# Four of the sixteen convolution pairs of a quantized feed-forward block go from TensorE to ScalarE and VectorE

### Which function is being tuned?

```python
x = L0_attn_x                                   # [16, 2048, 1024]
xn = _layernorm(x)
s = _L0_attn_ref(xn, ...)                       # linear attention with decay
h = bit_linear(xn, w1)                          # [16, 2048, 4096], int8 rows, ternary weights
h = depthwise_conv1d(h.transpose(0, 2, 1), conv_w, conv_b)   # 3 taps along the sequence, padding 1
h = silu(h.transpose(0, 2, 1))
g = silu(bit_linear(h, w2))                     # rows of h are quantized again
return x + s * g
```

### What was edited?

Pairs 1, 5, 9 and 13 of every group are no longer convolved by matmuls. ScalarE writes middle tap times row plus bias to an fp32 tile (`center`), VectorE adds the left and the right tap in place, one chunk in each of the two following slots (`conv_v`), and ScalarE applies SiLU to the pair at once. The diagonal weights of these pairs are no longer built, and the two fp32 tiles lie in their place.

```diff
+V_PAIRS = [1, 5, 9, 13]
+T_PAIRS = [n for n in range(NP) if n not in V_PAIRS]
+T_CHUNKS = [2 * n + cc for n in T_PAIRS for cc in range(2)]
...
-    diag = sbuf("diag", [128, HC * 3, 128], F16)
+    diag = sbuf("diag", [128, len(T_CHUNKS) * 3, 128], F16)
+    yv = [sbuf("yv%d" % i, [128, 2, GT], F32) for i in range(2)]
...
         def cv(i, n):
+            if n in V_PAIRS:
+                return
+            j = T_PAIRS.index(n)
+            q = len(T_PAIRS) * i + j
...
-            if 16 * i + n >= 2:
-                t.wait_ge(S["sil"], 16 * i + n - 1)
+            if q >= 2:
+                t.wait_ge(S["sil"], 16 * ((q - 2) // len(T_PAIRS))
+                          + T_PAIRS[(q - 2) % len(T_PAIRS)] + 1)
             for cc in range(2):
                 for kk in range(3):
-                    mm = t.matmul(out=psCD[n % 2][:, cc * 256:(cc + 1) * 256],
-                                  lhsT=diag[:, (2 * n + cc) * 3 + kk, :],
+                    mm = t.matmul(out=psCD[q % 2][:, cc * 256:(cc + 1) * 256],
+                                  lhsT=diag[:, (2 * j + cc) * 3 + kk, :],
...
+        def conv_v(i, n, cc):
+            q = len(V_PAIRS) * i + V_PAIRS.index(n)
+            c = 2 * n + cc
+            y = yv[q % 2][:, cc, :]
+            if cc == 0:
+                v.wait_ge(S["yc"], q + 1)
+                v.wait_ge(S["rh"], min(i + 1, NG))
+                if i == 2:
+                    v.wait_ge(S["re2"], 1)
+                v.wait_ge(S["lh"], 8 * i + n // 2 + 1)
+            v.scalar_tensor_tensor(
+                out=y, in0=ring[i % 3][:, c, 0:GT], scalar=convw[:, 3 * c:3 * c + 1],
+                in1=y, op0=ALU.mult, op1=ALU.add).then_inc(S["yw"], 1)
+            v.wait_ge(S["yw"], 2 * q + cc + 1)
+            inst = v.scalar_tensor_tensor(
+                out=y, in0=ring[i % 3][:, c, 2:GT + 2],
+                scalar=convw[:, 3 * c + 2:3 * c + 3],
+                in1=y, op0=ALU.mult, op1=ALU.add)
+            if cc == 1:
+                inst.then_inc(S["yd"], 1)
...
                 if do_q:
                     quant_h(i_q, k_q, 1)
+                for cc in range(2):
+                    u = k0 - 1 - cc
+                    if 0 <= u < 16 * NG and u % 16 in V_PAIRS:
+                        conv_v(u // 16, u % 16, cc)
...
         def silu(i, n):
...
+            if n in V_PAIRS:
+                q = len(V_PAIRS) * i + V_PAIRS.index(n)
+                s.wait_ge(S["yd"], q + 1)
+                s.activation(out=ring[i % 3][:, 2 * n:2 * n + 2, 1:GT + 1],
+                             in_=yv[q % 2][:, :, :],
+                             func=AF.Silu).then_inc(S["sil"], 1)
+                return
...
+        def center(i, n):
+            q = len(V_PAIRS) * i + V_PAIRS.index(n)
+            s.wait_ge(S["hev"], 16 * i + n + 1)
...
+            for cc in range(2):
+                c = 2 * n + cc
+                inst = copy(yv[q % 2][:, cc, :], ring[i % 3][:, c, 1:GT + 1],
+                            scale=convw[:, 3 * c + 1:3 * c + 2],
+                            bias=convb[:, c:c + 1])
+            inst.then_inc(S["yc"], 1)
...
+                u = k - 16
+                if 0 <= u < 16 * NG and u % 16 in V_PAIRS:
+                    center(u // 16, u % 16)
                 u = k - 16 - LC
                 if 0 <= u < 16 * NG:
                     silu(u // 16, u % 16)
```

More of the change, by code:

```diff
@@ L107, in build_nc @@
     diag_at = top
-    diag = sbuf("diag", [128, HC * 3, 128], F16)
+    diag = sbuf("diag", [128, len(T_CHUNKS) * 3, 128], F16)
+    yv = [sbuf("yv%d" % i, [128, 2, GT], F32) for i in range(2)]
+    top += 8192 * 3 - (top - diag_at)
     w2q_at = top
@@ L169, in build_nc @@
     psE, psF, psG, psH = ps["E"], ps["F"], ps["G"], ps["H"]
-    names = ["const", "xl", "xr", "st",
+    names = ["yc", "yd", "yw", "const", "xl", "xr", "st",
              "vs", "cst", "sum1", "w1m", "w1q", "w2m", "w2q", "bn", "xq",
@@ L341, in cv @@
             if i == 0:
-                t.wait_ge(S["dg"], n // 2 + 1)
-            if 16 * i + n >= 2:
-                t.wait_ge(S["sil"], 16 * i + n - 1)
+                t.wait_ge(S["dg"], j // 2 + 1)
+            if q >= 2:
+                t.wait_ge(S["sil"], 16 * ((q - 2) // len(T_PAIRS))
+                          + T_PAIRS[(q - 2) % len(T_PAIRS)] + 1)
             for cc in range(2):
                 for kk in range(3):
-                    mm = t.matmul(out=psCD[n % 2][:, cc * 256:(cc + 1) * 256],
-                                  lhsT=diag[:, (2 * n + cc) * 3 + kk, :],
+                    mm = t.matmul(out=psCD[q % 2][:, cc * 256:(cc + 1) * 256],
+                                  lhsT=diag[:, (2 * j + cc) * 3 + kk, :],
                                   rhs=ring[i % 3][:, 2 * n + cc, kk:kk + GT],
@@ L757, in vector_program @@
                     quant_w(1, W2_ORDER[j])
+                k0 = 16 * (p - 1) + m
                 i_q = p - 2 if m >= 7 else p - 3
@@ L859, in silu @@
                 s.wait_ge(S["rh"], min(i + 2, NG))
-            s.wait_ge(S["pcv"], 16 * i + n + 1)
+            if n in V_PAIRS:
[5 more added lines that the diff above has]
+                return
+            q = len(T_PAIRS) * i + T_PAIRS.index(n)
+            s.wait_ge(S["pcv"], q + 1)
             for cc in range(2):
@@ L863, in silu @@
                     out=ring[i % 3][:, 2 * n + cc, 1:GT + 1],
-                    in_=psCD[n % 2][:, cc * 256:(cc + 1) * 256], func=AF.Silu,
+                    in_=psCD[q % 2][:, cc * 256:(cc + 1) * 256], func=AF.Silu,
                     bias=convb[:, 2 * n + cc:2 * n + cc + 1])
             inst.then_inc(S["sil"], 1)
+        def center(i, n):
+            q = len(V_PAIRS) * i + V_PAIRS.index(n)
+            s.wait_ge(S["hev"], 16 * i + n + 1)
+            if q == 0:
+                s.wait_ge(S["w1q"], 1 + W1_ORDER.index(8))
+                s.wait_ge(S["ws2"], 16)
+            if q >= 2:
+                s.wait_ge(S["sil"], 16 * ((q - 2) // len(V_PAIRS))
+                          + V_PAIRS[(q - 2) % len(V_PAIRS)] + 1)
+            for cc in range(2):
[4 more added lines that the diff above has]
+            inst.then_inc(S["yc"], 1)
         def magnitudes(i, b):
@@ L1032, in gpsimd_program @@
                     gp.wait_ge(S["ws2"], 7)
[L1033 to L1039, removed]
+                    for b in range(len(T_PAIRS) // 2):
+                        for n in T_PAIRS[2 * b:2 * b + 2]:
+                            j = T_PAIRS.index(n)
+                            inst = gp.tensor_tensor(
+                                out=diag[:, 6 * j:6 * j + 6, :],
+                                in0=eyef.ap().unsqueeze(1).broadcast_to([128, 6, 128]),
+                                in1=convw[:, 6 * n:6 * n + 6].unsqueeze(2
+                                    ).broadcast_to([128, 6, 128]),
+                                op=ALU.mult)
+                        inst.then_inc(S["dg"], 1)
                 if 1 <= p <= NG and m % 2 == 1:
```

### What did one profiled run look like?

One profiled execution on the slowest core, in us unless ns is written; L12 is line 12 of the kernel. 1 busy time (PEld: TensorE's weight loads), 2 busy tenths in 40 slices (PEclk: granted clock), 3 DMA queues, 4 the chain that ended last, 5 costly groups with the idle time before them and its releaser, 6 DMA issues.

```text
span 1340.2 us, 24902 instructions; the slowest of 8 cores (1330.3 to 1340.2 us)
## 1 busy us (share of the span) xinstructions
PE 1182.4 (88%) x8666; PEld 836.1 (62%) x8666; DVE 879.0 (66%) x1294; ACT 666.3 (50%) x1097; POOL 179.0 (13%) x381
## 2 busy tenths in 40 slices
PE   0236577689999999999999999999999999999997
PEld 0124366567777777777777777777777777776543
DVE  3878868874857575666657484857575755646664
ACT  1247788744554545454545454454545454433530
POOL 0001903020202020110201020202020200000000
PEclk9997799889999999999999999999999999999999
DMA  8826723401010101010101101010101000000102
GB/s 246 272 105 222 280 90 135 185 17 64 33 64 33 56 9 64 33 64 33 64 33 41 56 33 64 33 64 33 64 17 60 22 33 32 33 32 33 64 36 75
DMA packets 23449, 97.94 MB, mean 73 GB/s; under 512 B 2848, under 2 KB 5536, under 8 KB 17952
## 3 DMA queue, kind: packets, MB, share of 16 engines
q1 hardware_dynamic: 23328, 96.35, 20.9%
HBM read 79.56 MB, written 16.78 MB: 72 GB/s over the span
## 4 chain that ended last, share of the span: by engine, by line
PE 79%; DVE 8%; issue 4%; ACT 4%; DMA 3%; POOL 1%; SPq 1%; DVEq 0%; ACTq 0%; POOLq 0%
PE psE L361 16%; PE psF L361 16%; PE psA L328 16%; PE psB L328 15%; PE psC L347 6%; PE psD L347 6%; DVE sb_raw L527 1%; DMA sb_raw<-w2r 1%; DMA sb_raw<-w1r 1%; ACT sb_raw L811 1%; PE psH L313 1%; DVE sb_sums L598 1%; PE psG L313 1%; DVE sb_bst L549 1%; DVE sb_qs L687 1%
## 5 line engine op out<-in xcount | busy, mean ns | idle before, releaser
L361 PE MATMUL psE<-sb_w2q,sb_h 128*128 128x512 fp8e4 x1024 | 388.2, 379 | 7.5 <-ACT sb_g L900 4.2
L361 PE MATMUL psF<-sb_w2q,sb_h 128*128 128x512 fp8e4 x1024 | 388.2, 379 | 0.0
L328 PE MATMUL psA<-sb_xqT,sb_w1q 128*128 128x256 bf16 x2048 | 256.2, 281 | 22.2 <-DVE sb_w1q L527 18.6
L328 PE MATMUL psB<-sb_xqT,sb_w1q 128*128 128x256 bf16 x2048 | 253.5, 279 | 21.5 <-DVE sb_w1q L527 19.0
L328 PEld LDWEIGHTS psA<-sb_xqT,sb_w1q 128*128 128x128 fp8e4 x2048 | 205.1, 101 | 76.0 <-issue 24.9
L328 PEld LDWEIGHTS psB<-sb_xqT,sb_w1q 128*128 128x128 fp8e4 x2048 | 203.9, 100 | 74.1 <-issue 23.7
L862 ACT ACTIVATE sb_h<-psD,sb_convb 128x256 f16<-128x256 f32 x256 | 107.8, 474 | 232.6 <-PE psD L347 232.6
L862 ACT ACTIVATE sb_h<-psC,sb_convb 128x256 f16<-128x256 f32 x256 | 107.7, 474 | 215.6 <-PE psC L347 215.6
L640 DVE TENSOR_TENSOR sb_h<-psB,sb_scolb 128x512 f16<-128x512 f32 x128 | 88.5, 691 | 140.7 <-PE psB L328 140.7
L687 DVE TENSOR_TENSOR sb_qs<-sb_h,sb_rb 128x1024 f32<-128x1024 f16 x128 | 156.4, 1222 | 21.3 <-ACT sb_rb L811 12.6
L361 PEld LDWEIGHTS psE<-sb_w2q,sb_h 128*128 128x128 f16 x1024 | 100.4, 98 | 110.1 <-issue 13.9
(11 more groups left out here) (130 smaller groups left out, 1106.5 us busy)
## 6 DMA issues: line engine op xcount, KB each, us to landing
sb_raw<-w2r SPq DMA_DIRECT2D x26, 1024.0 KB, 6.2
sb_xin<-x SPq DMA_DIRECT2D x16, 1024.0 KB, 4.9
sb_raw<-w1r SPq DMA_DIRECT2D x16, 1024.0 KB, 16.7
sb_xres<-x SPq DMA_DIRECT2D x32, 512.0 KB, 4.0
out<-sb_g SPq DMA_DIRECT2D x32, 512.0 KB, 2.9
sb_basis_f<-basis SPq DMA_DIRECT2D x1, 512.0 KB, 8.6
sb_basisT_f<-basisT SPq DMA_DIRECT2D x1, 512.0 KB, 8.6
sb_coef_f<-qc SPq DMA_DIRECT2D x1, 128.0 KB, 3.1
```

What stands on the lines that cost most here:

```text
L328: mm = t.matmul(out=psAB[m % 2][:, cc * 256:(cc + 1) * 256], lhsT=w1q[:, 2 * m + cc, dk, :], rhs=xqT[p % 2][:, dk, :], start=(dk == 0), st ...
L361: mm = t.matmul(out=bank[:, 0:512], lhsT=ring[i % 3][:, c, 1 + tl * 128: 129 + tl * 128], rhs=w2q[:, c, o:o + 512], start=(c == 0), stop=( ...
```

### How long did it take before?

| | before |
|---|---|
| median of 3 runs | 1342.27 us |
| profiled execution | 1341.77 us, span 1340.2 us on its slowest core |
| busy share of the span | TensorE 88%, VectorE 66%, ScalarE 50%, GpSimd 13% |
| 201 to 268 us (67 us): busy TensorE, VectorE, ScalarE | 47.24, 55.16, 53.70 us |
| 660 to 725 us (65 us): busy TensorE, VectorE, ScalarE | 65.00, 42.99, 31.31 us |
| granted clock of TensorE, 335 us to 1200 us | 1.00 |
| chain that ended last | TensorE 79%, VectorE 8%, issue 4%, ScalarE 4%, DMA 3% |
| of it: second product, first product, convolution | 32%, 31%, 12% |

### What was expected?

The prediction took the kernel to be bound by TensorE where the change acts, with the start paced by quantization on VectorE and ScalarE. It summed 1342 - 37 + 17 + 4 = 1326 us, with a range of 1304 to 1348 us.

### What happened to the run time?

Change in run time: -1.3%.

The changed kernel takes 1325.6 us (median of 4 runs, 1325.36 to 1326.51 us) beside 1343.58 us of the kernel before (median of 4 runs, 1341.99 to 1345.51 us): a ratio of 0.9872, with a 95% interval of 0.986 to 0.9884. The forecast was 1326 us.

The account below looks back on a forecast made before the run.

Parts of the forecast that it names:

- 14 groups gain 2.6 us each, 37 us: Four convolution pairs leave TensorE per group; the first two groups fall in or near the start, so about 14 gain: 37 us.
- TensorE waits 1 to 1.5 us a group, which gives back 17 us: Before the second product, TensorE was to wait 1 to 1.5 us a group for quantized hidden rows, giving back 17 us.
- the eviction and the hidden rows with their 3 us to spare: VectorE results in its loaded stretch: the eviction has a second bank to spare, the hidden rows' quantization about 3 us.
- VectorE works without a pause from 698 to 722 us: VectorE was read as busy from 698 us until the eviction at 722.29; the change puts some 3.3 us into that stretch.
- The start loses 4 us: In the start, where quantization on VectorE and ScalarE sets the pace, the change was to cost 4 us.
- Prices: VectorE: two operations a chunk, nearest row 0.42 us, 1.1 us with the wait; ScalarE: two taps a pair, about 0.47 us each.
- The rival of the forecast: Fused mixed-type operations cost 0.6 us, VectorE lags over 5 us, TensorE waits 3.3 us a group; 1355 us; slower: chance 0.20.

### Why was the prediction right, and where it was not?

The forecast was 1326 us and the kernel took 1325.6. The main cause is what it named: in the steady phases (a phase is 16 slots, read here as the time between the residual additions of two groups) TensorE worked without a gap, and every convolution pair that leaves it takes 0.66 us off its stream. With the two taps on VectorE left out, a phase fell from 71.39 to 68.75 us, which is 4 x 0.66. With the matmuls put back by convolving a neighbouring pair twice, the kernel took 1354.52 us beside 1340.95 before the change, and a phase without waits took 71.40 us, so in a phase no gain came from anywhere else. The changed kernel itself got to 70.01 us, because VectorE's new taps made TensorE wait for 1.25 us a phase.

That the total came within 1 us is in part luck. The forecast added up -37 + 17 + 4 = -16 us; the profiles show -34 us of gain, 14 us of waits in the steady phases, 2 us lost in the last two phases and 2.5 us in the start, -15.4 us. The gain was set too high, the waits and the start too high as well, and the errors cancel.

Point by point:

- **14 groups gain 2.6 us each, 37 us.** The rate was right, the count a little high. Twelve phases of 71.39 us would become 68.76 us (31.6 us), and the next, shorter phase, with part of it, went from 63.97 to 61.78 us (2.2 us): 34 us in all. The last two phases give nothing. The first of them rose from 42.94 to 44.86 us, and with the taps left out it was 42.46 us, so VectorE's taps eat the gain there. It is there, where the first product no longer fills the slots, that TensorE waits for the quantized hidden rows: 6.4 us behind the steady phases, against 3.3 before the change and 4.2 with the taps left out.
- **TensorE waits 1 to 1.5 us a group, which gives back 17 us.** The size was right: 70.01 us a phase where 68.75 were to be had, 1.25 us, 14 us over eleven phases. The place was wrong. The forecast put the wait before the second product, for the quantized hidden rows, and in the steady stretch TensorE never waits for them. It waits for two small attention products on VectorE: that of the queries with the decay row, before a matmul in slot 7, and that of the scores with the mask, before a matmul in slot 8. Before the change the mask product was done 1.60 us ahead of need; the taps of pair 5 put 1.96 us ahead of it, and TensorE comes earlier, since pair 5's own 0.66 us stood right before that matmul. The step that failed was to weigh only two results of VectorE, the eviction and the hidden rows with their 3 us to spare, and not every product that TensorE awaits in the crowded slots. So the size, worked out from the 3 us of another product, agrees by luck.
- **VectorE works without a pause from 698 to 722 us.** That reading missed a pause: at 710.17 us VectorE had stood idle for 0.95 us, waiting for the very matmul in slot 8 that itself awaits the mask product.
- **The order made the wait, at this load.** With the taps moved behind the rest of the slot's work, and not one instruction less, a phase took 69.01 us and the kernel 0.9763 of before (1310.11 us); the change as it stands took 0.9872. With pair 5 back on TensorE a phase took 69.41 us and the kernel 0.9813 of before (1316.5 us), less than with all four pairs moved. Less load does it as well: in the twelfth phase, where VectorE has no statistics to compute, the unaltered order gave its full 2.63 us.
- **The start loses 4 us.** The profiles show 2.5 us: the first residual addition came at 324.29 us in place of 321.81 us on the slowest cores, and the median of the eight cores rose from 316.8 to 319.3 us. It is the sum of two larger parts that the forecast did not have. With the taps left out the first addition came at 314.10 us (median 310.4), and with the taps moved behind the rest of the slot's work at 319.31 us (median 313.4): so the taps cost some 9 to 10 us there, and the rest of the change gains some 6 to 8. These are single profiles, and beside the last two the kernel before ran 2.6 us faster (1340.95 against 1343.58 us), so the parts are rough; which part of the change gains the 6 to 8 us was not tried.
- **Prices.** The two fused operations took 0.48 us each where 0.42 was assumed, and with their wait one chunk holds VectorE 1.0 us where 1.1 was assumed. ScalarE's middle tap took 0.587 us in place of 0.47; ScalarE had room for it, since with this work in place and the taps left out no wait of TensorE remained in the steady stretch. A slot of before lasts 71.39 / 16 = 4.5 us on average, not 4.1; no term of the sum used it.

The slowest core's spans add up: 2.5 us more in the start, 15.2 less in eleven phases, 2.6 less in the twelfth, 2.2 less in the next, 1.9 and 0.2 more at the end make 15.4 us less; the spans went from 1340.2 to 1324.9 us.

The rival of the forecast, that VectorE would lag by more than 5 us in each group, TensorE wait 3.3 us and the time end near 1355 us, did not come about: the fused operations cost 0.48 and not 0.6 us, and TensorE waited 1.25 us. What dearer operations would have cost was not tried.

### What carries over to other kernels?

When work moves from a full engine to one with room on average, look up the stretch of the phase in which that engine has hardly a pause, and list every result that the full engine takes from it there, small ones too, with the time to spare before each. Put the new operations behind those results: here four lines in another place were worth 1.0 us of a 70 us phase. Fewer operations can be the better choice too: one pair fewer can be faster than one more, if that pair's operations fall in the crowded slots, as pair 5's did (a phase of 69.41 us with three pairs moved, 70.01 us with four).

### What did the runs show of the hardware?

A fused multiply-add on VectorE with a weight per partition (256 elements, fp16 and fp32 in, fp32 out) took 476 to 484 ns, 54 to 62 ns more than the 422 ns of a plain product of the same size in fp32. The Trainium skill, VectorE: DVE Perf Modes, section "The TRN2 errata", gives (N + 151) / 0.96 ns for an fp32 sum of two tensors of N elements, which makes an estimate of 424 ns for 256 elements. The plain product's 422 ns agree, and the fused form takes longer than that.

ScalarE's middle tap, with scale and bias per partition, took 587 ns for 256 elements, against 474 ns for the SiLU from PSUM with only a bias per partition. The Trainium skill, ScalarE: Activation LUTs, section "What ACT_TABLE_LOAD costs", says that each such operand adds about 93 ns to 186 ns + 0.833 ns an element; with two of them that makes an estimate of 585 ns, and the 587 ns agree. With one of them it makes an estimate of 492 ns, and the SiLU, which reads PSUM, took 18 ns less.
